# A graph layer's node blocks: summed features turned and mixed in three chunks of 128 instead of four of 96

## What was changed

The 384 summed features are turned as three chunks of 128 columns instead of four of 96. A chunk now holds features of two components, so `fold` becomes a zero-padded matrix of 128 rows: 192 columns for the first chunk and 128 for each of the others. The chunks overlap in the output columns, so the second and third matmul of `mix` accumulate. To make this `fold`, the l2 weights come zero-padded in one array and the first phase runs twelve matmuls where it ran four, and ACT copies in four steps where it had three. In `entered`, PE takes `agg_copied` ahead of `mix` and no longer takes `aggT_ready`: ACT makes the copy of the turned sums before the copy of the sums. ACT's copy of the turned sums goes from 96 x 512 to 128 x 384.

```diff
-        wl2 = sb("wl2", [MID, 4, MID])
+        wl2 = sb("wl2", [MID, 2, 6, P])
-        fold = sb("fold", [MID, 2 * S + 2 * V])
+        fold = sb("fold", [P, 2 * MID + 8 * V])
-        aggT = sb("aggT", [MID, 4 * P])
+        aggT = sb("aggT", [P, 3 * P])
-        N_W = 6
+        N_W = 3
...
-            for to, fr in ((wl3s[:], w["Ws_l3"]), (wl3v[:], w["Wv_l3"]),
-                           (wl2[:, 0, :], w["Ws_l2_aT"]), (wl2[:, 1, :], w["Ws_l2_cT"]),
-                           (wl2[:, 2, :], w["Wv_l2_aT"]), (wl2[:, 3, :], w["Wv_l2_cT"])):
+            for to, fr in ((wl3s[:], w["Ws_l3"]), (wl3v[:], w["Wv_l3"]), (wl2[:], w["l2_T"])):
...
-            nc.scalar.activation(fold[0:64, 0:128], bank_o[0:64, 0:128], ACT.Copy)
-            nc.scalar.activation(fold[64:96, 0:128], bank_o[64:96, 0:128], ACT.Copy, scale=1.0 / math.sqrt(3.0))
-            nc.scalar.activation(fold[:, 128:192], bank_o[0:96, 128:192], ACT.Copy).then_inc(fold_done, 1)
+            nc.scalar.activation(fold[0:64, 0:192], bank_o[0:64, 0:192], ACT.Copy)
+            nc.scalar.activation(fold[64:96, 0:192], bank_o[64:96, 0:192], ACT.Copy, scale=1.0 / math.sqrt(3.0))
+            nc.scalar.activation(fold[96:128, 0:192], bank_o[96:128, 0:192], ACT.Copy)
+            nc.scalar.activation(fold[:, 192:448], bank_o[:, 192:448], ACT.Copy).then_inc(fold_done, 1)
...
             def transposed():
                 take(act, aggT_mm)
-                nc.scalar.copy(aggT[:], bank_t[0:MID, :]).then_inc(aggT_ready, 1)
+                return nc.scalar.copy(aggT[:], bank_t[:, 0:3 * P])
...
             for k in range(2):
-                nc.tensor.matmul(bank_o[0:MID, S * k:S * (k + 1)], wl2[:, k, :], wl3s[:], start=True, stop=True)
-            for k in range(2):
-                op = nc.tensor.matmul(bank_o[0:MID, 128 + V * k:128 + V * (k + 1)], wl2[:, 2 + k, :], wl3v[:],
-                                      start=True, stop=True)
+                nc.tensor.matmul(bank_o[:, MID * k:MID * k + S], wl2[:, k, 0, :], wl3s[:], start=True, stop=True,
+                                 skip_group_check=True)
+                for block_, at in enumerate((MID * k + S, 192 + 64 * k, 192 + 64 * k + V, 320 + 64 * k,
+                                             320 + 64 * k + V)):
+                    op = nc.tensor.matmul(bank_o[:, at:at + V], wl2[:, k, 1 + block_, :], wl3v[:], start=True,
+                                          stop=True, skip_group_check=True)
...
             def mix(first=None):
-                take(pe, aggT_ready)
                 take(pe, o_free)
                 to = bank_o[:, 0:2 * D].rearrange("p (k f) -> p k f", k=2)
-                op = nc.tensor.matmul(to[:, :, 0:S], aggT[:, 0:P], fold[:, 0:2 * S], start=True, stop=True,
-                                      skip_group_check=True)
-                if first is not None:
-                    op.then_inc(first, 1)
+                at = 0
+                for c, (f, width) in enumerate(((0, MID), (S, 2 * V), (S + V, 2 * V))):
+                    op = nc.tensor.matmul(to[:, :, f:f + width], aggT[:, P * c:P * (c + 1)], fold[:, at:at + 2 * width],
+                                          start=c == 0, stop=True, skip_group_check=True)
+                    at += 2 * width
+                    if c == 0 and first is not None:
+                        op.then_inc(first, 1)
+                op.then_inc(o_ready, 1)
+
+            def turn(free=None):
+                rows = agg[:].rearrange("p c f -> p (c f)")
                 for c in range(3):
-                    op = nc.tensor.matmul(to[:, :, S + V * c:S + V * (c + 1)], aggT[:, P * (c + 1):P * (c + 2)],
-                                          fold[:, 2 * S:2 * S + 2 * V], start=True, stop=True,
-                                          skip_group_check=True)
-                op.then_inc(o_ready, 1)
-
-            def turn(free=None):
-                for c in range(4):
-                    op = nc.tensor.transpose(bank_t[0:MID, P * c:P * (c + 1)], agg[:, c, :], ident[:])
+                    op = nc.tensor.transpose(bank_t[:, P * c:P * (c + 1)], rows[:, P * c:P * (c + 1)], ident[:])
                     if c == 0 and free is not None:
                         op.then_inc(free, 1)
                 op.then_inc(aggT_mm, 1)

             def entered(k, n, j):
                 with pe.If(k > 2):
+
+                    take(pe, agg_copied)
                     mix()
-                    take(pe, agg_copied)
                     carry(n, j, k)
                     turn(hotx_free)
                     pe.nop()
...
             for k in range(NB, NB + 3):
-                if k - 2 < NB:
-                    take(pe, agg_copied)
+                take(pe, agg_copied if k - 2 < NB else aggT_ready)
                 mix(sums_done if k == NB else None)
```

More of the change, by code:

```diff
@@ L539, in _ @@
                 if k - 3 < NB:
-                    transposed()
+                    op = transposed()
                 if k - 2 < NB:
                     evacuate(k % 2)
+                elif k - 3 < NB:
+                    op.then_inc(aggT_ready, 1)
                 stored()
@@ L851, in mix @@
             def mix(first=None):
-                take(pe, aggT_ready)
                 take(pe, o_free)
                 to = bank_o[:, 0:2 * D].rearrange("p (k f) -> p k f", k=2)
-                op = nc.tensor.matmul(to[:, :, 0:S], aggT[:, 0:P], fold[:, 0:2 * S], start=True, stop=True,
-                                      skip_group_check=True)
-                if first is not None:
-                    op.then_inc(first, 1)
-                for c in range(3):
-                    op = nc.tensor.matmul(to[:, :, S + V * c:S + V * (c + 1)], aggT[:, P * (c + 1):P * (c + 2)],
-                                          fold[:, 2 * S:2 * S + 2 * V], start=True, stop=True,
-                                          skip_group_check=True)
+                at = 0
[5 more added lines that the diff above has]
+                        op.then_inc(first, 1)
                 op.then_inc(o_ready, 1)
             def turn(free=None):
-                for c in range(4):
-                    op = nc.tensor.transpose(bank_t[0:MID, P * c:P * (c + 1)], agg[:, c, :], ident[:])
+                rows = agg[:].rearrange("p c f -> p (c f)")
+                for c in range(3):
+                    op = nc.tensor.transpose(bank_t[:, P * c:P * (c + 1)], rows[:, P * c:P * (c + 1)], ident[:])
                     if c == 0 and free is not None:
@@ L996 @@
     weights = {}
-    for k in ("Ws_l2_a", "Ws_l2_c", "Wv_l2_a", "Wv_l2_c"):
-        weights[k + "T"] = a["L0_gnn_" + k].T
+    l2 = np.zeros((MID, 2, 6, P), np.float32)
+    for h, kind in enumerate("ac"):
+        ws, wv = a["L0_gnn_Ws_l2_" + kind].T, a["L0_gnn_Wv_l2_" + kind].T
+        l2[:, h, 0, 0:MID] = ws
+        for block, (at, lo, hi) in enumerate(((MID, 0, V), (0, V, MID), (S, 0, S), (0, S, MID), (V, 0, MID))):
+            l2[:, h, 1 + block, at:at + hi - lo] = wv[:, lo:hi]
+    weights["l2_T"] = l2
     for k in ("Ws_l3", "Wv_l3", "W_fc1", "W_fc2"):
```

## The computation

```
edge_feat = concatenate([mid0a, mid0b, mid1a (3*S), mid1b (3*V)])       # S = 64, V = 32
agg = segment_sum(edge_feat, edge_dst) / sqrt(16)
m_s, m_v = agg[:, :96], agg[:, 96:].reshape(n, 96, 3)
m_s = m_s*attr_a @ Ws_l2_a + m_s*attr_c @ Ws_l2_c ;  m_v likewise with Wv_l2_a, Wv_l2_c
o_s, o_v = (m_s*mask) @ Ws_l3, (m_v*mask) @ Wv_l3
out = x + concat(C_S*s_s + C_X*o_s, C_S*s_v + C_X*o_v)                   # s_*: node self terms
```

## Baseline

| | |
|---|---|
| time, median of 3 runs | 2235.45 us (2234.03 to 2236.63) |
| profiled execution, its own time | 2230.17 us |
| its span in the profile | 2228.3 us |
| PE busy | 2136.6 us (96%) |
| ACT busy | 1851.2 us (83%) |
| DVE busy | 1741.9 us (78%) |
| POOL busy | 1598.0 us (72%) |
| mean granted TensorE clock | 0.993 of full speed |

### Its profile

How to read it: one execution, slowest core, us unless ns; L and a number is a source line. 1 busy time by engine, 2 the same in 40 slices (tenths; PEclk the granted TensorE clock), 3 DMA queues, 4 the chain that set the end, 5 groups by cost and what they waited for, 6 DMA issues and landing times. The chain is left out here.

```text
span 2228.3 us, 65892 instructions
## 1 busy us (share of the span) xinstructions
PE 2136.6 (96%) x10121; PEld 1489.7 (67%) x10122; DVE 1741.9 (78%) x5505; ACT 1851.2 (83%) x7078; POOL 1598.0 (72%) x1595
## 2 busy tenths in 40 slices
PE   7979999999999999999999999999999999999998
PEld 7956666666666666666666666666666766667776
DVE  8857777777777777777778788878788888888887
ACT  5868888888888888888888888888888888888886
POOL 1057777777777777777777777777777777777764
PEclk9979999999999999999999999999999999999999
DMA  5523232232333333333333333333333333333333
GB/s 181 156 64 69 69 69 67 69 70 69 72 71 74 76 70 74 73 73 78 74 78 78 72 78 79 78 75 79 77 79 76 80 83 78 76 81 76 81 79 63
DMA packets 252917, 176.31 MB, mean 79 GB/s; under 512 B 147965, under 2 KB 223462, under 8 KB 252894
## 3 DMA queue, kind: packets, MB, share of 16 engines
q0 software_dynamic: 75792, 129.45, 23.8%
q1 hardware_dynamic: 147792, 30.28, 6.9%
q10 hardware_dynamic: 29310, 16.31, 2.6%
HBM read 159.80 MB, written 16.05 MB: 79 GB/s over the span
## 5 line engine op out<-in xcount | busy, mean ns | idle before, releaser
L391 POOL DMA_INDIRECT G<-x_table,idx x1568 | 1588.2, 1013 | 539.9 <-issue 390.5
L461 ACT ACTIVATE work<-bank_b,attr 128x96 f32<-128x96 f32 x6272 | 1513.2, 393 | 326.1 <-ACTq L219 313.7
L893 PE MATMUL bank_c<-work 128*128 128x384 f32 x3136 | 1183.0, 497 | 30.1 <-PEq L219 20.1
L893 PEld LDWEIGHTS bank_c<-work 128*128 128x128 f32 x3136 | 549.4, 190 | 334.2 <-issue 148.4
L822 PEld LDWEIGHTS bank_b<-wfc,hid 128*128 128x128 f32 x3148 | 548.3, 191 | 225.2 <-issue 57.7
L822 PE MATMUL bank_b<-wfc,hid 128*128 128x192 f32 x3148 | 646.3, 328 | 15.3 <-PEq L219 15.1
L724 DVE TENSOR_TENSOR work<-work,G 128x256 f32<-128x256 f32 x1568 | 592.9, 419 | 0.0
L718 DVE TENSOR_TENSOR dot<-G,work 128x192 f32<-128x192 f32 x784 | 280.7, 358 | 378.7 <-DVEq L219 331.2
L709 DVE TENSOR_TENSOR work<-iota_f,rel 128x256 f32<-128x256 f32 x785 | 327.5, 417 | 30.0 <-DVEq L219 28.8
L728 DVE TENSOR_REDUCE work<-dot 128x64 f32<-128x192 f32 x784 | 285.9, 365 | 0.0
L719 DVE TENSOR_TENSOR work<-G,work 128x192 f32<-128x192 f32 x784 | 276.0, 352 | 0.0
(11 more groups left out here) (89 smaller groups left out, 648.1 us busy)
## 6 DMA issues: line engine op xcount, KB each, us to landing
G<-x_table,idx POOLq DMA_INDIRECT x1568
lens<-in_len_T SPq DMA_DIRECT2D x396, 20.0 KB
xin<-in_x SPq DMA_DIRECT2D x14, 560.0 KB, 5.6
x_table<-nodes SPq DMA_DIRECT2D x14, 560.0 KB, 3.3
xw<-in_x ACTq DMA_DIRECT2D x98, 80.0 KB
out<-outs ACTq DMA_DIRECT2D x97, 80.0 KB
idx<-in_src_q SPq DMA_DIRECT2D x396, 2.0 KB
attr<-in_attr_q SPq DMA_DIRECT2D x394, 8.0 KB
```

The lines of the kernel that those rows point to most:

```text
L391: pool.indirect_dma_start(out=G[:, n, j, :], out_offset=None, in_=x1, in_offset=bass.IndirectOffsetOnAxis(ap=idx[:, s, h * 2 + j:h * 2 + j ...
L461: op = nc.scalar.activation(wts[:, r, j, c, :], bank_b[h][:, col:col + MID], ACT.Copy, scale=attr[:, s, 2 * h + j, c:c + 1])
L893: op = nc.tensor.matmul(bank_c[:, bass.ds(q, 1), 0:FEAT].rearrange("p o f -> p (o f)"), hot[:, n, j, :], prod[:, n, j].rearrange("p c f -> ...
```

## Timing with the edit

About level: a run takes 0.33% less time than it did.

| | before | after |
|---|---|---|
| time, median of 8 runs | 2235.45 us (2230.71 to 2240.54) | 2227.68 us (2225.28 to 2229.67) |
| ratio, with 95% interval | | 0.9967 (0.9955 to 0.9979) |
| span of the profiled execution | 2228.3 us | 2223.5 us |
| PE busy | 2136.6 us | 2125.0 us |
| PE matmul instructions | 10121 | 9843 |

The kernel became 0.33% faster, 7.4 us of the 2235 us, within 4.7 and 10.1 us by the interval. Single executions scatter by several us, so the two spans (4.8 us apart) show where time went and not the exact amount.

What follows compares the result with a forecast made beforehand. POOL was taken to bound the early loop, PE the late one. Gains of 6 us behind 1900 us, 1 us before and 0.5 us in the tail, less 1 to 2 us at the head, gave about -6 us: 2229.5 us, range 2222 to 2236.

Steps and rivals of the forecast that it cites:

- The wait: Main loop, PE ahead of mix: taking one wait fewer gives perhaps 0.05 us per node block.
- POOL paces the early loop, PE the late one: Main loop: POOL issues gathers without a break early (1.30 us each); from 1900 to 2200 us PE sets the pace.
- The size per block, 0.2 to 0.25 us: PE in each node block: shorter mix, one transpose fewer and one wait fewer together save 0.2 to 0.25 us.
- The mix: PE in each node block: mix with 192, 128 and 128 columns takes about 0.77 us instead of 0.84 us.
- the missing transpose: PE's turn in each node block: one transpose of 128 columns fewer saves about 0.11 us.
- Which blocks count: Main loop: some 27 blocks behind 1900 us give 6 us, 1700 to 1900 us perhaps 1 us, POOL-paced blocks nothing.
- the tail: Serial tail at the kernel's end: the change saves 0.5 us there.
- The cost at the head: Kernel start: larger load and 24-instruction fold, ending at about 16 us, delay PE by 1 to 2 us, partly absorbed.
- the way to the other side: Prologue pushed back 4 us and more, PE waiting for the copy ahead of mix: kernel ends at 2240 us; slower 0.07.
- The total: Whole kernel: about -6 us, 2229.5 us predicted; faster by over 0.2% had chance 0.58.
- ACT's shorter copy of the turned sums: ACT in each node block: the shorter copy frees nothing that ends a wait, so no gain was counted.

## Review

### Why the prediction was right, and which of its terms were not

**The main cause.** The kernel became 7.4 us faster (ratio 0.9967, 0.9955 to 0.9979) mainly because PE has 0.23 us less to do in each node block, and this counts where PE sets the pace of the loop: in the last 51 of its 98 blocks, from 1542 us on, where a block ends every 8 to 12 tiles of edges. With two redundant transposes put into each turn, which give PE 0.22 us per block back and leave the rest of the change as it is, the kernel took 2232.22 us against 2232.91 us for the kernel before timed beside it, ratio 0.9999 (0.9989 to 1.0008): the gain was gone. The wait that PE no longer takes ahead of each mix adds 1 to 3 us by the traces, which the timings alone do not show, and the padded weight load at the head costs about 3 us against it.

**POOL paces the early loop, PE the late one: right.** In a stretch from 500 to 800 us POOL issued 230 gathers before and 229 after; from 1900 to 2200 us it went from 218 to 223 (220 and 221 in the two other kernels with the shorter block, 218 to 219 in the three others with the long one). Over the first 896 gathers the kernels with the shorter block took as long as those with the long one. All 98 blocks at 0.23 us would be 22.5 us; 7.9 us came out in the last 51 blocks, and nothing clear of the scatter ahead of them.

**The size per block, 0.2 to 0.25 us: right in sum where blocks are 8 tiles long (0.23 us, 11.00 to 10.77 us from one block's carry to the next), by two errors that cancel.** The carry is the 384-column matmul behind the mix. The mix gave 0.07 us as forecast, the missing transpose 0.10 us (0.11 forecast). The wait was put at 0.05 us in each block. In the 8-tile blocks it is worth nothing: with the old waits back in the changed kernel the cycle stayed at 10.77 us, and with the waits alone changed in the kernel before it stayed at 11.00 us. In some longer blocks it is worth more than forecast: one block near 1885 us took 13.18 us before and 13.03 us with only the waits changed, 13.08 us in the changed kernel and 13.23 us with the old waits put back into it. Over the last 51 blocks that made about 1 us in the kernel before and 3 us in the changed one; timed, 1.3 us (ratio 0.9994, 0.9983 to 1.0005) and 2.7 us (ratio 0.9979, 0.9970 to 0.9988, against 0.9967).

In the 8-tile blocks the carry made up for the wait: it became shorter, from 0.70 to 0.64 us, which was not foreseen. In the loop a 64-column matmul starts 0.11 us after the one ahead of it, just as a 128-column one does, and the weight loads beside them also start 0.11 us apart, so it is probably they that set the spacing there; no run changed them alone. After six such matmuls the carry's second instruction started 0.37 us after its first, against 0.32 us in the changed kernel. The page "TensorE: Matmul & The Clock Gate" of the Trainium skill, section "LDWEIGHTS (loading the stationary operand)", gives a weight load's time as its columns divided by 1.2, in ns, independent of the rows used; for 128 columns that is an estimate of 107 ns, and in the loop this trace agrees with its 0.11 us, for 96 rows as for 128. At the head it does not: the changed kernel's ten fold instructions with 128-column loads started 0.21 us apart (from 9.05 us to 11.15 us).

**Which blocks count: about right, too narrow.** The forecast was 6 us from the blocks behind 1900 us, 1 us from 1700 to 1900 us, nothing from earlier ones and 0.5 us from the tail. From carry to carry the 26 blocks behind 1894 us took 4.7 us less (310.3 to 305.6 us), as not all of them shrank by the full 0.23 us: one went from 12.61 to 12.59 us. The 14 blocks from 1707 to 1894 us gave 2.2 us and the 11 ahead of them, from 1542 us, another 1.0 us. The tail, from its first mix to the end, went from 11.4 to 10.9 us. That is 8.4 us where 7.5 us was forecast, with the wait's part in it.

**The cost at the head: the step that missed.** The prediction had the larger load and the longer fold delay PE by 1 to 2 us, partly absorbed, with the fold over at about 16 us, and named a longer push as the way to the other side. In the changed kernel the fold's weights came at 8.60 us, earlier than the 10.76 us before, and the fold was over by 13.9 us. What came late was x. With the padded load alone in the kernel before, four fold matmuls as ever, the kernel took 2235.54 us, ratio 1.0013 (1.0004 to 1.0022), 2.9 us, and the first transposes came at 17.21 us instead of 14.27 us. The longer fold costs nothing: PE was through with it and then idle for 3.39 us. The load's 576 KB, issued at 1.84 us, land in the same microseconds as the second chunk of x; DVE waits for x until 10.7 us instead of going on at 7.7 us. The mechanism is in the data's way, not on PE, and nothing absorbed it: the first gather came 2.9 us late too (122.06 us after 119.15 us). The page "DMA: Bandwidth & Descriptors" of the Trainium skill, section "Issuing engines are not separate DMA queues", says that transfers started by different engines run on the same 16 DMA engines and interleave. The traces agree: the load was issued by ACT and x by SyncE, and x came 3 us later. The padded array is also issued as one load and not four, so that the loads behind it started 1.6 us sooner; how much of the 3 us is its size and how much this order was not separated.

**The total, and what stays open.** The last 51 blocks (7.9 us) and the tail (0.5 us) less the load (2.9 us) make 5.5 us; the two profiled spans are 4.8 us apart, and the timed difference is 7.4 us (4.7 to 10.1 us). The 2 us between are within that interval and have no measured owner. So the forecast of 6 us was close partly by luck: more was gained in the loop and its tail than forecast (8.4 us, not 7.5 us), and more was lost at the head (2.9 us, not 1 to 2 us). ACT's shorter copy of the turned sums (582 ns on average, 635 ns before) stayed in the kernel with the two extra transposes, which came out at 0.9999; a small gain of it is neither shown nor excluded.

With the load and the fold taken from the head the changed kernel took 2221.08 us, ratio 0.9951 (0.9937 to 0.9965), an interval that overlaps the changed kernel's. In its trace the head was 2.3 us earlier, but DVE waited 2.55 us behind the load's new place in the middle of the prologue, so a place later still may be better; that was not tried.

### What to carry to other kernels

Where two engines take turns at setting the pace, price a saving by the stretch in which its engine is the one waited for: here 0.23 us in each of 98 blocks made 7 us and not 22. Judge a small term such as a wait over all the blocks in which it may count: the 8-tile blocks showed 0.00 us for it, another block 0.15 us. Count small matmuls by the spacing of their starts, since 64 columns cost as much as 128 when each brings its own weights. A constant that is padded on the host can pay for the padding at the head of the kernel, where its load competes with the first input (2.9 us here). Loading it later is worth a try, but it can hold up another engine there, as it did here.

### What the runs showed of the hardware

The granted TensorE clock fell in the prologue of some executions and not of others, even with the same prologue: between 30 and 40 us it was 1.00 in the kernel before and 0.83 in the kernel before with only the waits of the main loop changed. It was 0.83 in the changed kernel and 0.69 in the changed one with the old waits.

```profile
30.00:40.00 10.00, 8.40 (x80) 8.27 (x79) 9.78 (x31) 7.25 (x20) 0.57 (x1) 1.00 0.42 120
```

```profile
30.00:40.00 10.00, 7.64 (x57) 7.50 (x56) 9.70 (x33) 5.35 (x14) 1.49 (x3) 0.83 0.47 126
```

```profile
30.00:40.00 10.00, 6.81 (x41) 6.67 (x41) 9.70 (x33) 4.25 (x11) 1.29 (x3) 0.69 0.35 103
```

```profile
30.00:40.00 10.00, 7.95 (x60) 7.95 (x61) 9.78 (x30) 5.26 (x15) 0.57 (x1) 0.83 0.40 118
```

These are the kernel before, the changed kernel, the changed kernel with the old waits, and the kernel before with only the waits changed, in this order: PE got through 80, 57, 41 and 60 matmuls in the same 10 us. The first gather started at 119.15, 123.55, 124.49 and 120.55 us. The last of these prices the dip at 1.4 us (120.55 - 119.15), with no padded load in it. The two kernels with the padded load at the head and no such dip started the first gather at 122.06 and 122.09 us, so of the changed kernel's 4.4 us at this point the load made about 3 and the dip about 1.5. A single profile of each kernel would have put all of it on the change.

What PE did before it fell differs. In all seven traces PE stops once at this place to wait for DVE. In the three without a dip it was idle there for 1.60 to 1.75 us, in the four with one for 2.14 to 3.19 us, and the clock then stood at 0.50, the lower level of 1.2 GHz, for some microseconds. The end of that idle time and one microsecond behind it, in the kernel before and then in the changed kernel (the rows of 1 us give span, PE busy with the count of matmuls, granted clock, DMA share, GB/s):

```profile
32.02 0.55 PE L777 MATMUL bank_b<-ident,work 128*128 128x128 f32 x3 [1.60 <-DVE work L577]
...
36.00:37.00 1.00, 1.00 (x12) 1.00 0.94 221
```

```profile
35.05 0.55 PE L784 MATMUL bank_b<-ident,work 128*128 128x128 f32 x3 [2.36 <-DVE work L582]
...
36.00:37.00 1.00, 1.00 (x7) 0.50 0.00 0
```

Why PE came to this place sooner in some executions than in others, and so idled longer, is not shown.
